# Totals of boundary-crossing count blocks alternate with the additions of the sums on DVE, and are stored as 128 partitions

## The diff under test

In a half with a total to do, the totals and the additions alternate: total 0, addition 0, totals 1 and 2, addition 1, and so on, with total 10 last. The five tile numbers of a half are loaded before the first addition, in every half. The wait for the totals' buffer is a function of its own. The stores of totals carry all 128 partitions in place of 125.

```diff
-        def add(pair, b, first=False):
-            tile = dve.value_load(tiles_of[0:1, ds(pair, 1)], min_val=0, max_val=T - 1)
+        def tile_of(pair):
+            return dve.value_load(tiles_of[0:1, ds(pair, 1)], min_val=0, max_val=T - 1)
+
+        def add(pair, b, tile, first=False):
             if not first:
                 wait_slot(dve, added, pair)
             wait_slot(dve, summed, pair + (1 if b % 2 or b == NB - 1 else 2))
...
-                counts.vector_late(dve, i, h, heads)
+                late = counts.is_head(i - 1, h, heads)
+                if late:
+                    counts.total_room(dve, i - 1, h)
                 if not (first and h == 0):
+                    pair = (i * 2 + h - 1) * NB
+                    tiles = [tile_of(pair + b) for b in range(NB)]
                     for b in range(NB):
-                        add((i * 2 + h - 1) * NB + b, b, first and b == 0)
+                        if late:
+                            counts.total(dve, i - 1, h, 2 * b)
+                        add(pair + b, b, tiles[b], first and b == 0)
+                        if late:
+                            counts.total(dve, i - 1, h, 2 * b + 1)
+                    if late:
+                        counts.total(dve, i - 1, h, 2 * NB)
...
-            sp.dma_start(self.dram[0:P, ds(at, 1), :], self.totals[0:P, h, n:n + 1, :]).then_inc(self.heads_stored[h], 16)
+            sp.dma_start(self.dram[:, ds(at, 1), :], self.totals[:, h, n:n + 1, :]).then_inc(self.heads_stored[h], 16)
...
+    def total_room(self, dve, i, h):
+        if not isinstance(i, int) or i * 2 + h - T >= 2:
+            wait_slot(dve, self.heads_stored[h], (i - T // 2 - 1 + h) * (16 * HEADS))
+
+    def total(self, dve, i, h, n):
         k = i * 2 + h - T
...
+        g = n // 4
+        if n % 4 == 0:
             wait_slot(dve, self.head_grouped, k * len(self.head_groups) + g + 1)
...
+        o = k * HEADS + n
+        if not isinstance(o, int) or o:
+            wait_slot(dve, self.totalled, o)
+        last = self.totals[:, h, n - 1, :] if n else self.totals[:, 1 - h, HEADS - 1, :]
+        self.nc.vector.scalar_tensor_tensor(out=self.totals[:, h, n, :], in0=last, scalar=self.goes_on[:, ds(o, 1)],
+                                            in1=self.banks[g][:, n % 4 * 128:(n % 4 + 1) * 128], op0=ALU.mult,
+                                            op1=ALU.add).then_inc(self.totalled, 1)
```

More of the change, by code:

```diff
@@ L37 @@
 BLOCKS_C = BUCKETS + WINDOWS
-assert T % 2 and PIECES < 2 * AGGREGATE_STEPS
+assert HEADS == AGGREGATE // 2 + 1 and T % 2 and PIECES < 2 * AGGREGATE_STEPS
 EXPERTS, TOPK = 8, 2
@@ L1127, in _ @@
         for b in range(NB):
-            add(PAIRS - NB + b, b)
+            add(PAIRS - NB + b, b, tile_of(PAIRS - NB + b))
         dve.wait_ge(added, PAIRS)
@@ L1279, in vector_piece @@
             self.make(dve, i, h, here)
-    def vector_late(self, dve, i, h, heads):
-        if self.is_head(i - 1, h, heads):
-            self.total(dve, i - 1, h)
     def vector_end(self, dve):
-        last = PIECES - 1
-        self.total(dve, last // 2, last % 2)
+        i, h = (PIECES - 1) // 2, (PIECES - 1) % 2
+        self.total_room(dve, i, h)
+        for n in range(HEADS):
+            self.total(dve, i, h, n)
     def make(self, dve, i, h, heads):
@@ L1304, in make @@
                                          of[:, at, :].unsqueeze(2).broadcast_to(shape), ALU.is_equal).then_inc(self.hot_made, 1)
-    def total(self, dve, i, h):
+    def total_room(self, dve, i, h):
+        if not isinstance(i, int) or i * 2 + h - T >= 2:
+            wait_slot(dve, self.heads_stored[h], (i - T // 2 - 1 + h) * (16 * HEADS))
+    def total(self, dve, i, h, n):
         k = i * 2 + h - T
-        if not isinstance(i, int) or k >= 2:
-            wait_slot(dve, self.heads_stored[h], (i - T // 2 - 1 + h) * (16 * HEADS))
-        for g, (a, b) in enumerate(self.head_groups):
+        g = n // 4
+        if n % 4 == 0:
             wait_slot(dve, self.head_grouped, k * len(self.head_groups) + g + 1)
[L1312 to L1320, removed]
+        o = k * HEADS + n
[5 more added lines that the diff above has]
+                                            op1=ALU.add).then_inc(self.totalled, 1)
     def tensor_piece(self, pe, i, h, heads):
```

## The computation

```python
src, dst: 50000 edges, sorted by dst        # 3125 nodes, 256 features
def _L0_gnn_ref(x, weight, adj_val, edge_row, edge_col):
    support = jnp.matmul(x, weight)
    msgs = adj_val[:, None] * support[edge_col]
    out = jax.ops.segment_sum(msgs, edge_row, num_segments=x.shape[0])
    return out
...
x = x + _L0_gnn_ref(_layernorm(x, axis=-1), L0_gnn_weight, edge_weight, src, dst)
x = x + _L0_ffn_ref(...)[0]
x = x + _L1_gnn_ref(...)      # the same edges again: segment sums over src, dst without weights
x = x + _L1_ffn_ref(...)[0]
```

## Where the time went without the edit

| quantity | value |
|---|---|
| time, median of 3 | 2073.89 us |
| profiled execution: time, span | 2075.78 us, 2074.0 us |
| busy: PE, DVE, ACT, POOL | 1448.3, 1105.4, 656.7, 623.7 us |
| DVE busy from 700 to 800 us, from 800 to 900 us | 70.45, 69.55 us |
| first total, last total begins | 658.8 us, 945.3 us |
| stores of totals issued | 664.16 to 961.74 us |

### One profiled run, no edit

How to read it: one execution, slowest core, us unless ns; L and a number is a source line. 1 busy time by engine, 2 the same in 40 slices (tenths; PEclk the granted TensorE clock), 3 DMA queues, 4 the chain that set the end, 5 groups by cost and what they waited for, 6 DMA issues and landing times. The chain is left out here.

```text
span 2074.0 us, 35430 instructions
## 1 busy us (share of the span) xinstructions
PE 1448.3 (70%) x9404; PEld 1164.2 (56%) x9405; DVE 1105.4 (53%) x2238; ACT 656.7 (32%) x1716; POOL 623.7 (30%) x639
## 2 busy tenths in 40 slices
PE   0155326777777555552589999999269979957997
PEld 0133214555555444442579999999255444537996
DVE  8999978888887676775511111111550030461445
ACT  3344422555553111120134444444130010023443
POOL 0253124777777655551322222222000000000000
PEclk9955557999999887775589999999679979978999
DMA  3000002555555433351378888887526437001001
GB/s 120 0 25 13 25 22 91 169 169 171 165 183 142 117 99 95 99 88 29 134 286 321 315 318 317 319 318 274 132 83 212 135 106 228 0 1 46 14 18 32
DMA packets 100737, 281.47 MB, mean 136 GB/s; under 512 B 43310, under 2 KB 57776, under 8 KB 85569
## 3 DMA queue, kind: packets, MB, share of 16 engines
q1 hardware_dynamic: 74098, 208.03, 28.8%
q0 software_dynamic: 26560, 72.49, 12.8%
HBM read 234.37 MB, written 46.09 MB: 135 GB/s over the span
## 5 line engine op out<-in xcount | busy, mean ns | idle before, releaser
L1079 POOL DMA_INDIRECT g0a_got<-support,g0a_idx x440 | 419.1, 952 | 234.9 <-issue 127.4
L1142 PE MATMUL psum<-g0a_got,g0a_hot 128*125 128x256 f32 x880 | 225.9, 402 | 68.5 <-DMA g0a_got<-support,g0a_idx 40.0
L1066 ACT ACTIVATE g0a_hot<-g0a_match,g0a_by 128x125 f32<-128x125 bf16 x440 | 132.3, 386 | 334.9 <-DVE g0a_match L1098 334.9
L1142 PEld LDWEIGHTS psum<-g0a_got,g0a_hot 128*125 128x125 f32 x880 | 160.6, 193 | 121.3 <-issue 50.2
L2307 PE MATMUL psum<-f0e_rows_t,f0e_weights 128*128 128x128 f32 x1792 | 214.5, 278 | 9.1 <-ACT f0e_hidden L2285 8.0
L2307 PEld LDWEIGHTS psum<-f0e_rows_t,f0e_weights 128*128 128x128 f32 x1792 | 212.0, 194 | 14.3 <-issue 10.8
L2285 ACT ACTIVATE f0e_hidden<-psum,f_bias 128x128 f32<-128x128 f32 x448 | 160.0, 367 | 188.3 <-PE psum L2307 161.4
L2320 PE MATMUL psum<-f0e_weights,f0e_hidden 128*128 128x256 f32 x896 | 202.7, 380 | 0.0
L1794 PE MATMUL psum<-g1s_blocks,g_split 125*128 125x500 f16 (+1 forms) x875 | 181.3, 359 | 5.4 <-DVE g_split L1526 4.9
L2320 PEld LDWEIGHTS psum<-f0e_weights,f0e_hidden 128*128 128x128 f32 x896 | 166.1, 190 | 20.0
L1107 DVE TENSOR_TENSOR x_now<-x_now,psum 125x256 f32 x220 | 92.4, 420 | 114.3 <-DVE x_now L1107 58.4
(11 more groups left out here) (423 smaller groups left out, 2168.0 us busy)
## 6 DMA issues: line engine op xcount, KB each, us to landing
f0e_weights<-in_f_w SPq DMA_DIRECT2D x112, 1024.0 KB, 5.0
g1s_blocks<-counts SPq DMA_DIRECT2D x45, 800.0 KB, 4.5
counts<-g1n_blocks SPq DMA_DIRECT2D x25, 800.0 KB
g0a_got<-support,g0a_idx POOLq DMA_INDIRECT x440, 2.9
counts<-g1n_totals SPq DMA_DIRECT2D x196, 31.2 KB
f0e_weights<-backs SPq DMA_DIRECT2D x5, 1120.0 KB
x_now<-in_x SPq DMA_DIRECT2D x1, 3125.0 KB
support<-g_support SPq DMA_DIRECT2D x5, 625.0 KB
```

The lines of the kernel that those rows point to most:

```text
L1066: nc.scalar.activation(hot[:, h * H + k, :], match[:, h, k // 2, 1:P + 1, k % 2], ACT.Copy, scale=by[:, h, k:k + 1]).then_inc(weighted, 1)
L1079: nc.gpsimd.indirect_dma_start(out=got[:, h * H + k, :], out_offset=None, in_=values, in_offset=bass.IndirectOffsetOnAxis(ap=idx[:, h, k:k ...
L1142: mm = nc.tensor.matmul(ps[b], hot[:, k, :], got[:, k, :], start=(e == 0), stop=(e == 1))
```

## Measured

New time over old: 0.9661, so faster.

The changed kernel takes 2004.1 us (median of four runs, 2002.38 to 2004.74), where the kernel before took 2073.68 us beside it: a ratio of 0.9661, 95% interval 0.9644 to 0.9678. About 70 us are gone, two and a half times what was forecast and outside the range. The span fell from 2074.0 to 2003.0 us.

What follows compares the result with a forecast made beforehand. DVE was taken to pace the stretch, until SyncE's stores limit it at 15.0 us a piece: 1.9 us gained a piece, 27 us over 14 looped pieces, 2074 - 27 = 2047 us, range 2030 to 2062.

Steps and rivals of the forecast that it cites:

- The place: End of first part, 18 pieces of boundary-crossing blocks: DVE paces, GpSimd needs 12.4 us a piece, all gain on path.
- how much of DVE's idle time goes: In a looped piece, about half of DVE's 5.0 us idle goes, 2.5 us, so DVE would need 14.4 us.
- SyncE's floor of 15.0 us: SyncE's stores of totals in arrears take 1.364 us each, 15.0 us per 11, limiting the gain to 1.9 us a piece.
- another possible course, at 2035 us: If 128 partitions shorten the store itself, DVE sets the pace at 14.4 us or less; time nears 2035 us.
- The way to slower: TensorE's count products wait for later totals, sums queue behind; DVE loses 1 us a piece net, about 2088 us; slower 0.06.

## Afterwards

### Why the prediction was wrong

The direction and the place were right, and the size was too small: forecast 27 us, measured 70. Two terms of the sum were mis-sized: how much of DVE's idle time goes, and how fast SyncE can store.

**The place.** The boundary-crossing blocks of edge counts are made in 18 pieces. In a piece DVE makes eleven running totals and adds five sums to x, each to the tile whose number it loads into a register, and SyncE stores the eleven totals one by one. The forecast said that DVE paces this stretch; that GpSimd's gathers need less; and that the whole gain there lies on the path because the next part starts behind a barrier. All three held. The first total began at 658.8 us before and at 657.8 after, and the next part began 71.9 us earlier; the period of a piece fell from 16.85 to 12.69 us, and 17 x 4.16 = 71 us is the whole gain. 65 of them lie in the 14 pieces that run in a loop (17.20 to 12.56 us each), the ones that the forecast counted.

**First failed step: how much of DVE's idle time goes.** The forecast took half of the 5.0 idle us of a piece, 2.5 us. In the trace after, 1.2 us are left. The mechanism was the right one, a wait on the operation just before that another operation hides, but it was taken to cover the loads of tile numbers only in part, and with them the forecast had 2.5 us where 3.8 went. With alternation kept and each number loaded just before its addition, every addition but the first of a piece had 0.62 to 0.75 us of idle time before it, and the kernel took 2042 us with a period of 15.04 us. Loaded together ahead of the first total, all five left no gap: DVE still has some 5 us of one-hot arrays and the comparison to do there. The two measures are each worth about as much: with the totals in one row again, but the loads together, the kernel took 2037 us with a period of 14.87 us.

**Second failed step: SyncE's floor of 15.0 us.** The forecast read from stores that followed each other without a wait that SyncE needs 1.364 us for each and 15.0 us for a piece of 11, and let this floor end the sum. The floor was real for the old store: with stores of 125 partitions put back into the changed kernel it took 2040 us, near the forecast, SyncE issued a store every 1.331 us without a pause, and DVE stood still 38 us ahead of the totals. But the change alters that very store. With 128 partitions it takes 1.11 us ((225.64 - 8.0) / 196), 12.2 us a piece. The forecast named this as another possible course, at 2035 us, and gave it no weight in the sum; it also left DVE at 14.4 us or little less there, the first failed step over again (2.5 us over 14 pieces would be 2039 us).

The new shape matters not by its size but by its spread. Beside its rows a store moves 16 packets of 4 bytes with 128 or 112 rows, 15 with 120 and 5 with 125, taken here as the number of DMA engines that it goes over; with 112 rows the kernel took 2004.65 us, with 120 rows 2051.45 us. The Trainium skill (DMA: Bandwidth & Descriptors, section "Why a DMA increments its semaphore by 16 and not by 1") says that the largest number up to 16 that divides the row count is taken, and that for the engines left out the issuing sequencer makes the increments itself. The packet counts agree with the first exactly. With the second agrees that in the kernel before, with 125 rows, the semaphores of the stores change 1176 times, six times a store: once for each of five engines, and once more, for the first store 0.46 us after its issue and ahead of the other five. Its likely price is this: outside the two instructions that the trace records for a store (0.038 + 0.293 us with 125 rows, 0.029 + 0.332 with 128) SyncE spends 1.331 - 0.331 = 1.00 us with 125 rows and 1.11 - 0.361 = 0.75 us with 128; with 120 and 112 rows it is 1.00 and 0.75 us as well. That the 0.25 us are spent on that increment was not shown.

**The way to slower.** It was feared that TensorE's count products and the sums, now released later, would hold DVE up by 1 us a piece. They do not: over 170 us of the stretch the additions wait 1.7 us in all for TensorE's sums, and TensorE waits for gathers (33.7 us) where it waited for DVE.

**The main cause.** DVE, which paced the stretch, lost 3.8 of 5.0 idle us a piece through alternation and early loads together; and stores of 128 rows let SyncE follow, without which the time is 2040 us. The new stores alone, in the kernel before, are worth 7.5 us. Undone one at a time, the new stores cost 36 us, the early loads 38 and the alternation 33, 107 in all where 70 were gained: with any one missing, the period falls back to between 14.5 and 15.0 us, and the other two cannot show their worth. The gain ends where GpSimd begins to set the pace: its gathers now follow each other every 1.25 us with 0.6 us of waiting in 170 us, 12.5 us for ten against 12.56 us for a looped piece. DVE (12.3 us for a piece without waits on others) and SyncE (12.2 us) are so close behind that a quicker GpSimd alone would gain little; this is an estimate from these traces, and no run tried it.

### What to carry to other kernels

A floor that is read from another engine's queue has to be checked against the diff: if the change touches what that queue does, the old rate is no bound. Here five loads into registers cost nothing behind long operations of their engine, as long as no wait ahead of them held the queue up, and 0.62 to 0.75 us each between the waits of a group; the place of a load in the program is worth a look. When each part of a change removes a limit of about the same height, the cost of undoing one part is not its share of the gain. Before a row of small stores is called slow for their bytes, look whether the row count is divisible by 16, as 112 and 128 are here and 120 and 125 are not; the packet count of the queue tells it.

### What the hardware showed that was not expected

A store of 120 rows over 15 DMA engines was slower to issue than one of 125 rows over 5: 1.392 against 1.331 us a store, and about 11 us in the kernel's time; the issuing instruction itself took 0.359 against 0.293 us. A store of 128 rows, though it makes 14 packets more than one of 125, came out 0.22 us cheaper for the queue that issues it (1.11 against 1.331 us). And on DVE a total that waits on the total just before has 0.20 us of idle time before it in the loop, 0.545 us from one to the next, where in an unrolled piece of the kernel before eleven take 4.31 us, 0.39 us each; that the register in which the loop keeps the awaited value is what makes the difference was not tried.
